# The first routing of a mixture of experts: which operand of the router matmul is stationary

**Profile.** The page is one execution under the profiler, slowest core; times in us unless marked ns, Lnnn a source line. Parts: engine busy times, 40 slices in busy tenths (PEclk is TensorE's granted clock), DMA queues, the critical chain, the costliest instruction groups (busy, mean ns, idle before and its releaser), DMA issues. The chain is left out here.

```text
span 3453.8 us, 87088 instructions
## 1 busy us (share of the span) xinstructions
PE 3071.0 (89%) x35228; PEld 2553.2 (74%) x35228; DVE 2386.9 (69%) x5233; ACT 1389.5 (40%) x2928; POOL 1631.9 (47%) x1800
## 2 busy tenths in 40 slices
PE   8449999999867999999999999999884499999998
PEld 8338999999734777777777777777663389999998
DVE  6756666666458888888888888788746566666664
ACT  2053333333223555455454554554440533333333
POOL 2125555554166555565555555554212145555542
PEclk9999999999967999999999999999995599999999
DMA  6612333232100000000000000000001023333321
GB/s 204 182 37 69 70 68 70 67 68 46 22 16 9 19 18 21 18 19 19 18 21 18 19 19 18 17 12 15 14 14 46 28 74 62 68 67 71 68 53 19
DMA packets 122605, 154.01 MB, mean 45 GB/s; under 512 B 27873, under 2 KB 108385, under 8 KB 122081
## 3 DMA queue, kind: packets, MB, share of 16 engines
q1 hardware_dynamic: 82608, 97.03, 9.1%
q0 software_dynamic: 30720, 42.62, 7.8%
q10 hardware_dynamic: 8880, 8.79, 0.7%
HBM read 101.34 MB, written 55.45 MB: 45 GB/s over the span
## 5 line engine op out<-in xcount | busy, mean ns | idle before, releaser
L694 DVE TENSOR_TENSOR act_low<-th,act 128x512 fp32r<-128x512 f32 x320 | 368.1, 1150 | 223.3 <-ACT act L673 223.3
L673 ACT ACTIVATE act<-th 128x512 fp32r<-128x512 f32 x320 | 202.2, 632 | 596.4 <-DVE th L691 596.4
L688 DVE SCALAR_TENSOR_TENSOR th<-th,bank 128x512 f32<-128x512 f32 x320 | 219.1, 685 | 268.1 <-ACT th L670 267.9
L591 PE MATMUL bank<-wd,act 128*128 128x256 f32 x1280 | 363.9, 284 | 0.0
L591 PE MATMUL bank<-wd,act_low 128*128 128x256 f32 x1280 | 362.3, 283 | 0.0
L591 PE MATMUL bank<-wd_low,act 128*128 128x256 f32 x1280 | 362.2, 283 | 0.0
L670 ACT ACTIVATE th<-bank 128x512 f32<-128x512 f32 x320 | 191.3, 598 | 296.9 <-PE bank L591 287.3
L701 POOL DMA_INDIRECT d<-tmp_xn,source x160 | 168.3, 1052 | 298.4 <-ACT dT L650 163.3
L1013 PE MATMUL bank<-h2T,w_fc 128*128 128x128 f32 x2048 | 283.2, 287 | 3.4 <-ACT h2T L1139 0.6
L591 PE MATMUL bank<-dT,wg 128*128 128x512 f32 (+1 forms) x768 | 277.2, 361 | 3.0 <-DVE dT_low L680 3.0
L186 POOL TENSOR_SCALAR ro<-ro 128x8 f32<-128x8 f32 x64 | 13.6, 213 | 554.4 <-DVE ro L1279 554.4
(11 more groups left out here) (270 smaller groups left out, 7989.3 us busy)
## 6 DMA issues: line engine op xcount, KB each, us to landing
stage<-in_wg SPq DMA_DIRECT2D x16, 1024.0 KB, 4.8
stage<-in_wu SPq DMA_DIRECT2D x16, 1024.0 KB, 4.9
stage<-in_wd SPq DMA_DIRECT2D x16, 1024.0 KB, 5.2
x<-in_x SPq DMA_DIRECT2D x16, 512.0 KB, 6.0
tmp_xn<-xn ACTq DMA_DIRECT2D x16, 512.0 KB, 6.2
x<-tmp_x SPq DMA_DIRECT2D x64, 128.0 KB, 2.1
out<-x SPq DMA_DIRECT2D x64, 128.0 KB, 1.7
tmp_xn<-xn SPq DMA_DIRECT2D x64, 128.0 KB, 1.9
```

The lines of the kernel that those rows point to most:

```text
L591: m = nc.tensor.matmul(out, left[x].bitcast(F32R), right[y].bitcast(F32R), start=first and n == 0, stop=last and n == 2)
L673: nc.scalar.activation(act_[t % RING][0][:, :].bitcast(F32R), th[q][:, :], ACT.Copy).then_inc(act_lead, 1)
L688: v.scalar_tensor_tensor(th[q][:, :], th[q][:, :], 1.0, self.bank[:, q, :], ALU.add, ALU.mult).then_inc(gate_used, 1)
L694: v.tensor_tensor(rest[:, :].bitcast(F32R), th[q][:, :], lead[:, :], ALU.subtract).then_inc(act_ready, 1)
```

**Old kernel.**

- time, median of 3 runs: 3452.28 us (3451.47 to 3455.97)
- profiled execution: time, span: 3456.08 us, 3453.8 us
- busy: PE, PEld (weight loads), DVE, ACT, POOL: 3071.0, 2553.2, 2386.9, 1389.5, 1631.9 us
- mean granted TensorE clock, as a share of full: 0.958
- mean DMA traffic over the span: 45 GB/s

**Task.**

```python
def _layernorm(x, axis=-1, eps=1e-05):
    m = jnp.mean(x, axis=axis, keepdims=True)
    v = jnp.var(x, axis=axis, keepdims=True)
    return (x - m) / jnp.sqrt(v + eps)
...
    def _L0_ffn_ref(x, router_w, wg, wu, wd):
...
        logits = xf @ router_w.T
        probs = jax.nn.softmax(logits, axis=-1)
        topw, topi = jax.lax.top_k(probs, K)
...
    x = x + 0.5 * _L0_ffn_ref(_layernorm(x, axis=-1), ...)
    x = x + _L0_attn_ref(_layernorm(x, axis=-1), ...)
    x = x + 0.5 * _L0_ffn_ref(_layernorm(x, axis=-1), ...)
```

**Modification.** The router becomes the stationary operand (128 rows, 8 columns) and the 512 turned tokens of a group are streamed against it, in two halves of D. The result has experts on 8 partitions and tokens in columns. ScalarE copies it to SBUF, and TensorE turns it back in four transposes of 8x128. The turned blocks have two pairs of PSUM banks instead of three; the freed pair takes the new result. VectorE keeps the logits one turn of its loop later, and the early steps of the choice begin one turn later.

```diff
+            rated_t = [self.temp(tmp, f"rated_t{u}", [E, J * P]) for u in range(2)]
...
-                for g in range(GROUPS + 3):
+                for g in range(GROUPS + 4):
...
-                    if 0 <= g - 3 < GROUPS:
-                        keep(g - 3)
-                    if g == 14:
+                    if 0 <= g - 4 < GROUPS:
+                        keep(g - 4)
+                    if g == 15:
                         v.wait_ge(logit_kept, 12)
-                    if g >= 14:
+                    if g >= 15:
                         next(early)
...
             def act():
+                def keep_rated(g):
+                    nc.scalar.wait_ge(rated_mm, g + 1)
+                    need(nc.scalar, logit_mm, g - 1)
+                    nc.scalar.activation(rated_t[g % 2][:, :], bank[0:E, 4 + g % 2, :], ACT.Copy).then_inc(rated_kept, 1)
+
                 for g in range(GROUPS):
-                    u, pair = g % U, g % 3
+                    u, pair = g % U, g % 2
...
-                    need(nc.scalar, logit_mm, g - U + 1)
+                    need(nc.scalar, rated_mm, g - U + 1)
...
                     e.then_inc(xt_ready, 1)
-                    if g == 13:
+                    if g > 0:
+                        keep_rated(g - 1)
+                    if g == 14:
                         self.rate_exp(0, 0, rows, cols, p[:, :, :])
+                keep_rated(GROUPS - 1)
...
                 def turn(g):
-                    u, pair = g % U, g % 3
+                    u, pair = g % U, g % 2
                     nc.tensor.wait_ge(xn_ready, g + 1)
-                    need(nc.tensor, xt_ready, g - 2)
+                    need(nc.tensor, xt_ready, g - 1)
...
                 def rate(g):
+
                     u = g % U
                     nc.tensor.wait_ge(xt_ready, g + 1)
+                    need(nc.tensor, rated_kept, g - 1)
+                    for k in range(KD):
+                        m = nc.tensor.matmul(bank[0:E, 4 + g % 2, :], self.router[:, k, :], xt[u][:, :, k, :], start=k == 0, stop=k == KD - 1)
+                    m.then_inc(rated_mm, 1)
+
+                def back(g):
+                    nc.tensor.wait_ge(rated_kept, g + 1)
                     need(nc.tensor, logit_kept, g - 1)
                     for j in range(J):
-                        for k in range(KD):
-                            m = nc.tensor.matmul(bank[:, 6 + g % 2, j * E:(j + 1) * E], xt[u][:, j, k, :], self.router[:, k, :], start=k == 0, stop=k == KD - 1)
-                    m.then_inc(logit_mm, 1)
+                        t = nc.tensor.transpose(bank[:, 6 + g % 2, j * E:(j + 1) * E], rated_t[g % 2][:, j * P:(j + 1) * P], self.c("ident")[0:E, 0:E])
+                    t.then_inc(logit_mm, 1)
...
                     rate(g)
+                    if g > 0:
+                        back(g - 1)
+                back(GROUPS - 1)
```

More of the change, by code:

```diff
@@ L197, in route_first @@
             xn_kept = [self.sem(f"r1_xn_kept{u}") for u in range(U)]
-            stats, rstd, xn_ready, turned, xt_ready, logit_mm, logit_kept = (
-                self.sem("r1_" + n) for n in ("stats", "rstd", "xn_ready", "turned", "xt_ready", "logit_mm", "logit_kept"))
+            stats, rstd, xn_ready, turned, xt_ready, rated_mm, rated_kept, logit_mm, logit_kept = (
+                self.sem("r1_" + n) for n in ("stats", "rstd", "xn_ready", "turned", "xt_ready", "rated_mm", "rated_kept", "logit_mm", "logit_kept"))
             def sp():
```

**Forecast.** TensorE was taken to bound the routing stage; 3.3 us removed against 1.9 and 0.8 added saves 0.6 us a group, 9 over 16 groups, less about 1 us at the end: 3444 us, 3437 to 3451 in 8 of 10.

**Effect.** Change in run time: -0.69%.

The changed kernel takes 3429.82 us (median of 4, 3427.71 to 3432.98) beside 3454.12 us for the kernel before (median of 4, 3451.47 to 3456.3): a ratio of 0.9931, 95% interval 0.9916 to 0.9946, or 24 us less. The forecast was 3444 us with 3437 to 3451: the right side, a third of the size, and the range missed.

The account below looks back on a forecast made before the run.

Parts of the forecast that it names:

- at full granted clock: Routing stage, 20 to 60 us: TensorE busy all 20.00 us of each slice, 97 instructions, 206 ns each, paying for weight loads.
- The slots: TensorE prices per group: 16 removed matmuls at 206 ns, 3.3 us; four added 512-column matmuls at 474 ns, 1.9 us.
- The unseen term: Token transposes in a routing group: counted among its 24 TensorE instructions at 206 ns each, 4.95 us in all.
- the four transposes back, priced at today's slots: Small transposes added to each routing group, priced like the stage's existing TensorE instructions: 0.8 us.
- TensorE sets the pace, VectorE's 3.2 us come next: Routing stage: TensorE's group falls from 4.95 to about 4.35 us, still above VectorE's 3.2 us a group.
- what the stage gains reaches the end: Everything behind the routing stage starts earlier, since the stage ends at a barrier; 9 us of TensorE time over 16 groups.
- The feared counter: Routing stage: transfers or ScalarE's longer chain hold groups at 5 us or more, about 3454 us; slower overall 0.05.

**Why the prediction was right in direction and wrong in size.**

The main cause of the gain is TensorE's clock in the routing stage, which rose from 1.2 to 2.4 GHz. By the measured parts below, the operand swap as such saves no TensorE time at either clock. In the kernel before, a group of 512 tokens took 5.01 us at the low clock: 1.74 us for its eight transposes and 3.27 us for its 16 short matmuls. With wide streams added to that kernel, the result thrown away and nothing removed, the clock rose and the same 24 instructions took 1.00 + 1.81 = 2.81 us. The changed kernel's group takes 3.18 us of TensorE at the high clock, and 3.30 us on average with short waits. From the third group's transposes to the 16th's the stage took 65.17 us before (21.23 to 86.40) and 42.84 us after (20.73 to 63.57), which is 22.3 of the 24 us. Term by term, from start to start in the traces:

| a group's part | 1.2 GHz | 2.4 GHz |
|---|---|---|
| 8 transposes of tokens | 1.74 us; 1.88 us ahead of wide matmuls | 1.00 to 1.02 us, ahead of wide matmuls |
| 16 short matmuls (before) | 3.27 us | 1.81 us |
| 4 wide matmuls (after) | 3.51 us (in the kernel before with wide streams added, before its clock rose) | 1.82 us |
| 4 transposes back (after) | not measured | 0.34 us |
| the kernel before, sum | 5.01 us | 2.81 us |
| the kernel after, sum | over 5.39 us (1.88 + 3.51) | 3.18 us |

At one clock the swap costs: 1.82 + 0.34 - 1.81 = 0.35 us a group at the high one, and 5.39 - 5.01 = 0.38 us plus the way back at the low one. These are sums of parts; no run had the swapped stream at the low clock throughout, nor the old stream alone at the high one. What the swap buys is a stream under which the clock rises and stays.

- **The step that failed: the stage was taken to run "at full granted clock", so that its pace of 206 ns an instruction was the price of the weight loads.** The recorded 1.00 was believed. With the same loads left in and the wide streams added, the 24 instructions took 2.81 us a group in place of 5.01: the pace was the low clock's. When ten useless wide matmuls raised the clock ahead of the first group, it fell again within the first group's short matmuls, and from there the stage ran with the same 97 instructions in 20 us, now recorded at 0.50; the kernel took 3454.39 us beside 3454.74 us. The sign was there to be read in the kernel before: f32 transposes of the same 128x128 shape took 425 ns each in this stage, and 294 ns in the attention, as the groups of instructions from 300 us on show:

```profile
L892 PE MATMUL bank<-const,h 128*128 128x128 f32 x256 | 53.6, 294 | 24.8 <-ACT h L1053 24.4
```

- **The slots mixed two clocks.** The removed matmuls were priced at 206 ns, the low clock's price, and the added ones at 474 ns, read from the attention at the high clock. Their difference, 0.6 us a group, is not a saving that could exist: at one clock it is a loss of 0.35 us or more. The forecast got its sign right by luck, because the clock did rise.
- **The unseen term: the eight transposes.** They were held to stay at their slot of 206 ns; they fell from 1.74 to 1.02 us a group. TensorE's work in a group fell by 5.01 - 3.18 = 1.8 us, not by 0.6. Of the 1.2 us that the forecast lacked, 0.7 us lie here and nearly all of the rest in the next term.
- **A term sized too large: the four transposes back, priced at today's slots, 0.8 us.** They cost 0.34 us.
- **Right: TensorE sets the pace, VectorE's 3.2 us come next.** The group ended at 3.30 us on average, 3.18 us of it TensorE's. VectorE, busy 18.80 of 20 us, then had about 3.1 us of work a group and waited for the ratings 4.0 us in all, after 28.7; TensorE waited for VectorE's tokens 0.7 us between 23 and 66 us. The two now nearly share the pace, so a still shorter group of TensorE alone would gain little here (an estimate from these numbers, not run).
- **Right: what the stage gains reaches the end.** The stage's last VectorE step starts 23.9 us earlier, and the medians differ by 24.3 us.
- **The feared counter did not come:** transfers went from 210 to 236 GB/s up to 299 to 305, and ScalarE, with two pairs of banks and one copy more a group, held TensorE up for 0.3 us in all (the wait before the transposes back).

That one program can run at either pace was seen directly: the kernel before with one wide product added per group took 3435.82 us in an execution with groups of 3.76 us and 3454.69 us in one where six groups ran mostly at the low clock, up to 7.12 us each.

The Trainium skill, "TensorE: Matmul & The Clock Gate" (Part 1: The HAM clock gate), has two clock levels, half and full rate, and says that the low one is the default and that activity releases it; the traces agree on the levels with 0.50 and 1.00 and with transposes of 1.95 and 1.09 us for eight. That activity releases the low level they bear out only in part: the kernel before kept TensorE busy for all 72 us from 20 to 92 us and stayed low. Its section "Seeing it yourself" warns that a trace's clock events are unreliable; here the record was 1.00 over a stretch whose durations are those of 0.50, in the kernel before and, from 24 to 40 us, in the execution that took 3454.69 us.

**What to carry to other kernels.**

Before a TensorE price is carried from one stage to another, compare the duration of one shape in both: the granted clock of a stretch before the first recorded change can be a filled gap, and 421 ns against 273 ns for the same transpose tells the clock where the record does not. A stretch of short matmuls, each behind a full weight load, can show TensorE 100% busy and yet run at half clock; there, ask of a change first whether it moves the clock, and only then how many loads it saves. Half of the wide streams made the gain come and go from one execution to the next, so a kernel near such an edge is timed in many executions before it is called one or the other.

**What the runs showed of the hardware.**

- 16 matmuls of 8 columns with 128x128 loads, back to back between groups of eight transposes, did not raise the clock from 1.2 to 2.4 GHz in 72 us, with TensorE busy without a gap (granted 0.50 from 20 to 92 us, in the run with wide matmuls ahead of the stage). There the clock had fallen about 0.9 us into the first 16, some 1.8 us after a wait of 1.90 us.
- A 128x128 transpose in f32 took 421 ns from start to modelled end at the low clock and 273 ns at the high one (medians of the kernel before and after); spaced start to start, 218 and 128 ns.
- From 80 to 100 us, when the choice of experts begins, the changed kernel ran at a granted 0.50 where the kernel before is shown at 1.00, again ahead of its first clock record. The 360 small matmuls of its search took 27.1 us, 241 ns each, in both; nothing in their durations shows another clock.
